# A pipelined decoder layer: setup placed in the order of first use, loop orders and stages set anew

## What was changed

Setup pieces are moved behind operations of the first tiles: the rope transposes behind the first transpose of x, the copies of the rope table from ScalarE to VectorE, the split of w_v behind the first xnT copies and the first q product, the preparation of the feed-forward weights behind the first maximum. No engine waits for all small loads ahead of its loop any more; TensorE waits for them where it first uses them. SyncE issues w_q ahead of the rope tables and w_k behind them, loads x of the second tile ahead of w_v, and issues the small loads at once. Stages, the order of operations of each engine, and the sharing of the PSUM areas are set anew. The diff is cut; of TensorE's and VectorE's new orders it shows the operations alone.

```diff
-    LAST_STAGE = 10
+    LAST_STAGE = 9
...
-        def run(eng, body):
-            for s in range(1, LOOP_FROM):
+        def run(eng, body, first=-1):
+            for s in range(first, LOOP_FROM):
...
-        C_PROBS_T, C_ATTEND, SCORES = range(3)
-        in_slot0 = [(7, a_cpT), (7, a_coT), (3, d_sub)]
-        c_probs_t_psum = c_attend_psum = scores_psum = slot[0]
-        V, Q, PROBS_T, ATTEND = range(4)
-        in_slot1 = [(3, a_v), (2, d_q), (4, a_pT), (4, a_oT)]
-        v_psum = q_psum = probs_t_psum = attend_psum = slot[1]
-        K, C_SCORES = range(2)
-        in_slot2 = [(2, d_k), (5, d_csub)]
-        k_psum = c_scores_psum = slot[2]
-        X2_T, OUT, FFN, X1_T, C_Q = range(5)
-        in_bank0 = [(9, a_x2T), (5, d_x1), (9, a_f), (5, a_x1T), (5, a_cq)]
-        x2_psum = out_psum = ffn_psum = x1_psum = c_q_psum = bank[0]
-        X_T, C_K, C_V, C_OUT = range(4)
-        in_bank1 = [(2, a_xT), (5, a_ck), (6, a_cv), (7, d_x2)]
-        x_psum = c_k_psum = c_v_psum = c_out_psum = bank[1]
+        SCORES, Q, C_ATTEND = range(3)
+        in_slot0 = [(2, d_sub), (0, d_q), (5, a_coT)]
+        scores_psum = q_psum = c_attend_psum = slot[0]
+        PROBS_T, C_SCORES, V = range(3)
+        in_slot1 = [(3, a_pT), (4, d_csub), (1, a_v)]
+        probs_t_psum = c_scores_psum = v_psum = slot[1]
+        ATTEND, C_PROBS_T, K = range(3)
+        in_slot2 = [(3, a_oT), (5, a_cpT), (0, d_k)]
+        attend_psum = c_probs_t_psum = k_psum = slot[2]
+        C_V, C_Q, X2_T, OUT, FFN = range(5)
+        in_bank0 = [(5, a_cv), (4, a_cq), (7, a_x2T), (3, d_x1), (7, a_f)]
+        c_v_psum = c_q_psum = x2_psum = out_psum = ffn_psum = bank[0]
+        X1_T, X_T, C_OUT, C_K = range(4)
+        in_bank1 = [(4, a_x1T), (0, a_xT), (6, d_x2), (3, a_ck)]
+        x1_psum = x_psum = c_out_psum = c_k_psum = bank[1]
 
         def read_out(held, me, s):
 
@@ -239,7 +239,7 @@
                 tile = Tile(s.base, s.off + 1 - stage - (len(held) - 1 - me + back) // len(held))
                 if tile.exists():
                     return done, tile.n + 1
-            return rope_ready, 1
+            return (rope_ready, 1) if held is in_bank0 else (ident_loaded, 16)
...
-            sp.dma_start(w_qk[1][:], w_k).then_inc(w_in[1], 16)
+            sp.dma_start(w_qk[0][:], w_q).then_inc(w_in[0], 16)
             for table in range(2):
                 for twice in range(2):
                     sp.dma_start(rope_raw[:, table, twice, :], rope_in[table][0:SEQ, :]).then_inc(rope_loaded, 16)
-            sp.dma_start(w_qk[0][:], w_q).then_inc(w_in[0], 16)
+            sp.dma_start(w_qk[1][:], w_k).then_inc(w_in[1], 16)
+            sp.dma_start(x_in[1][:], x[P:2 * P, :]).then_inc(x_loaded[1], 16)
...
+                t1, t2, t3, t8 = (s.tile(stage) for stage in (1, 2, 3, 8))
+                if tx.exists():
+                    if not tx.looped:
+                        if tx.exists(2):
+                            sp.wait_ge(a_xn[0], tx.n - 1)
+                    sp.dma_start(x_in[tx.par][:], x[bass.ds(tx.n * P, P), :]).then_inc(x_loaded[tx.par], 16)
+                if t2.exists():
+                    if t2.exists(2):
+                        sp.wait_ge(d_x1, t2.n - 1)
+                    sp.dma_start(x_res[t2.par][:], x[bass.ds(t2.n * P, P), :]).then_inc(res_loaded[t2.par], 16)
+                if t1.exists():
+                    sp.wait_ge(d_qsin, t1.n + 1)
+                    if t1.exists(1):
+                        sp.wait_ge(g_q, t1.n)
+                    sp.sem_inc(s_to_q)
+                    swap(q_swap, q_sin, q_swapped)
+                if t1.exists():
+                    sp.wait_ge(d_ksin, t1.n + 1)
+                    if t1.exists(1):
+                        sp.wait_ge(g_k, t1.n)
                     sp.sem_inc(s_to_k)
                     swap(k_swap, k_sin, k_swapped)
...
                 if t3.exists():
...
-            step(Step(-1))
-            for i in range(3):
-                sp.wait_ge(w_in[i], 16)
+                    if t3.exists(2):
+                        sp.wait_ge(t_cv, t3.n - 1)
+                    sp.sem_inc(s_to_c)
+                    sp.dma_start(ctxT[t3.par][:], ctx_t[:, bass.ds(t3.n * P, P)]).then_inc(ctx_loaded[t3.par], 16)
+                if t8.exists():
+                    sp.wait_ge(g_y, t8.n + 1)
+                    sp.dma_start(out[bass.ds(t8.n * P, P), :], y[t8.par][:]).then_inc(y_stored[t8.par], 16)
+
             for dst, src in rest_loads:
                 sp.dma_start(dst, src).then_inc(rest_in, 16)
-            step(Step(0))
-            run(sp, step)
+            run(sp, step, 0)
...
+                t0, t1, t2, t3, t4, t5, t6, t7 = (s.tile(stage) for stage in (0, 1, 2, 3, 4, 5, 6, 7))
...
                         pe.wait_ge(rest_in, ALL_REST)
+                    mm(c_v_psum[:, 0:D], ctxT[t5.par][:], cwv[:].rearrange("p a c -> p (a c)"),
+                       start=True, stop=True).then_inc(t_cv, 1)
...
+                    transpose(x1_psum[:, 0:P], x1n[:], ident[:]).then_inc(t_x1T, 1)
...
+                    transposes(probs_t_psum, probs[:].rearrange("p h k -> p (h k)")).then_inc(t_pT, 1)
...
+                    transpose(x_psum[:, 0:P], xn[:], ident[:]).then_inc(t_xT, 1)
...
+                        pe.wait_ge(rope_loaded, 4 * 16)
+                        for table in range(2):
+                            last = transpose(bank[0][:, table * SEQ:(table + 1) * SEQ],
+                                             rope_raw[:, table, :, :].rearrange("p a d -> p (a d)"), ident[0:SEQ, 0:SEQ])
+                        last.then_inc(rope_turned, 1)
...
+                    mm(c_q_psum[:, 0:P], cwq[:], x1nT[:], start=True, stop=True).then_inc(t_cq, 1)
...
                     scores().then_inc(t_s, 1)
...
+                    attend(t3).then_inc(t_o, 1)
...
+                    pe.wait_ge(a_cq, t4.n + 1)
                     cross_scores().then_inc(t_cs, 1)
...
+                    mm(c_out_psum[:, 0:D], coT[:], cwo[:], start=True, stop=True).then_inc(t_cout, 1)
...
+                    transpose(x2_psum[:, 0:P], x2n[:], ident[:]).then_inc(t_x2T, 1)
...
+                    transposes(c_probs_t_psum, cprobs[:].rearrange("p h k -> p (h k)")).then_inc(t_cpT, 1)
...
+                        pe.wait_ge(rest_in, ALL_REST)
...
+                    out_proj(t3).then_inc(t_out, 1)
...
+                        pe.wait_ge(rest_in, ALL_REST)
...
+                    mm(c_k_psum[:, 0:P], cwk[:], ctxT[t3.par][:], start=True, stop=True).then_inc(t_ck, 1)
...
+                    projection_t(q_psum, w_qk[0], xnT[t0.par]).then_inc(t_q, 1)
...
+                    mm(ffn_psum[:, 0:D], x2nT[:], fw[:], start=True, stop=True).then_inc(t_ffn, 1)
...
+                    projection(v_psum, t1).then_inc(t_v, 1)
...
+                    projection_t(k_psum, w_qk[1], xnT[t0.par]).then_inc(t_k, 1)
...
+                    pe.wait_ge(*read_out(in_slot0, C_ATTEND, s))
...
+                        pe.wait_ge(a_cpT, t5.n + 1)
...
+                    cross_attend().then_inc(t_co, 1)
...
+                    if not t1.exists(1):
+                        act.wait_ge(w_in[2], 16)
+                        copy(wv_hi[:], w_v[:]).then_inc(act_setup, 1)
+                        act.wait_ge(mask_loaded, 16)
+                        act.wait_ge(ident_loaded, 16)
+                        copy(ident_bf[:], ident[:])
+                        copy(mask_bf[:], mask[:]).then_inc(act_setup, 1)
...
-            act.wait_ge(rope_turned, 1)
-            copy(rope_c[:], bank[0][:, 0:SEQ])
-            copy(rope_s[:], bank[0][:, SEQ:2 * SEQ]).then_inc(rope_ready, 1)
-            step(Step(-1))
-            act.wait_ge(w_in[2], 16)
-            copy(wv_hi[:], w_v[:]).then_inc(act_setup, 1)
-            copy(ident_bf[:], ident[:])
-            act.wait_ge(mask_loaded, 16)
-            copy(mask_bf[:], mask[:]).then_inc(act_setup, 1)
-            step(Step(0))
-            act.wait_ge(rest_in, ALL_REST)
...
                     times(k_sin, k_psum, rope_s).then_inc(d_ksin, 1)
...
                     times(k_cos, k_psum, rope_c).then_inc(d_k, 1)
...
+                    reduce(nmean[0][:], mv[0][:, 0:1], AX_X, ALU.add, negate=True).then_inc(d_nm[0], 1)
...
+                        dve.wait_ge(rope_turned, 1)
+                        nc.vector.tensor_copy(rope_c[:], bank[0][:, 0:SEQ])
+                        nc.vector.tensor_copy(rope_s[:], bank[0][:, SEQ:2 * SEQ]).then_inc(rope_ready, 1)
...
                     nc.vector.reciprocal(cinv[:], csum[:]).then_inc(d_cinv, 1)
...
+                    dve.wait_ge(x_loaded[t0.par], t0.landed)
+                    nc.vector.bn_stats(stats[0][:], x_in[t0.par][:]).then_inc(d_stats[0], 1)
...
+                    reduce(pmax[:], by_head(scores_psum[:], SEQ), AX_X, ALU.max).then_inc(d_max, 1)
...
+                        dve.wait_ge(rest_in, ALL_REST)
+                        ts(fw[:], fw_raw[:], 0.0, 2.0, ALU.is_ge, ALU.mult).then_inc(fw_doubled, 1)
```

(247 more changed lines are left out.)

287 lines of the change are left out of this document (63 added, 224 removed).

## The computation

```python
# attention: D = 128, 16 heads of 64
qkv = jnp.einsum('bse,ef->bsf', x, W_qkv)
q = rotary_embedding(q, seq_len, HEAD_DIM)
k = rotary_embedding(k, seq_len, HEAD_DIM)
scores = jnp.einsum('bqhd,bkhd->bhqk', q, k) * scale
scores = jnp.where(mask, scores, NEG_INF)
weights = jax.nn.softmax(scores, axis=-1)
out = jnp.einsum('bhqk,bkhd->bqhd', weights, v)
return jnp.einsum('bsf,fe->bse', out, W_out)
...
# cross-attention: 16 heads of 8
qh = (q @ Wq.T + bq).reshape(B, Nq, H, D).transpose(0, 2, 1, 3)
kh = (k @ Wk.T + bk).reshape(B, Nkv, H, D).transpose(0, 2, 1, 3)
vh = (v @ Wv.T + bv).reshape(B, Nkv, H, D).transpose(0, 2, 1, 3)
attn = jax.nn.softmax(jnp.einsum('bhqd,bhkd->bhqk', qh, kh) * scale, axis=-1)
out = jnp.einsum('bhqk,bhkd->bhqd', attn, vh)
return out @ Wo.T + bo
...
# feed-forward
w = (weights >= 0.0).astype(x.dtype) * 2.0 - 1.0
y = jnp.einsum('bsi,oi->bso', x, w)
y = y * scale + bias
y = jnp.clip(y, -MAX_VAL, MAX_VAL)
...
x = x + _L0_attn_ref(_layernorm(x, axis=-1), L0_attn_W_qkv, L0_attn_W_out)
x = x + _L0_xattn_ref(_layernorm(x, axis=-1), ctx_1024, ctx_1024, ...)
x = x + _L0_ffn_ref(_layernorm(x, axis=-1), L0_ffn_weights, L0_ffn_scale, L0_ffn_bias)
```

## Baseline

| | before |
|---|---|
| time, median of 3 runs | 988.21 us (988.15 to 988.46) |
| profiled execution: time, span | 987.84 us, 986.0 us |
| TensorE matmul busy | 936.9 us (95%) |
| TensorE weight load busy | 846.4 us (86%) |
| VectorE busy | 879.4 us (89%) |
| GpSimd busy | 805.6 us (82%) |
| ScalarE busy | 715.2 us (73%) |
| mean granted TensorE clock | 0.988 |

### Profiler output for the unedited kernel

How to read it: one execution, slowest core, us unless ns; L and a number is a source line. 1 busy time by engine, 2 the same in 40 slices (tenths; PEclk the granted TensorE clock), 3 DMA queues, 4 the chain that set the end, 5 groups by cost and what they waited for, 6 DMA issues and landing times.

```text
span 986.0 us, 45696 instructions
## 1 busy us (share of the span) xinstructions
PE 936.9 (95%) x18882; PEld 846.4 (86%) x18882; DVE 879.4 (89%) x1476; ACT 715.2 (73%) x1542; POOL 805.6 (82%) x967
## 2 busy tenths in 40 slices
PE   1799999999999999999999999999999999999975
PEld 1788888899899899989989998999999899989863
DVE  1789999989999999999999999999999999999862
ACT  2167777778778777877787787778778777877773
POOL 1567888888898889888888988898898889888764
PEclk9899999999999999999999999999999999999996
DMA  3444334334333433443343334334343433433300
GB/s 121 102 100 101 88 82 99 88 80 101 89 92 86 106 81 86 100 95 89 82 106 82 90 94 100 86 80 106 85 93 88 106 80 84 102 93 88 86 16 15
DMA packets 64403, 87.45 MB, mean 89 GB/s; under 512 B 13536, under 2 KB 47456, under 8 KB 64352
## 3 DMA queue, kind: packets, MB, share of 16 engines
q1 hardware_dynamic: 64352, 86.73, 37.2%
HBM read 15.37 MB, written 4.19 MB: 20 GB/s over the span
## 4 chain that ended last, share of the span: by engine, by line
PE 90%; DMA 2%; SPq 2%; POOL 2%; issue 2%; ACT 1%; DVE 1%; POOLq 0%; ACTq 0%; DVEq 0%
PE slot L342 23%; PE bank L383 11%; PE slot L407 11%; PE slot L391 6%; PE slot L376 6%; PE slot L367 6%; PE slot L400 5%; PE slot L348 3%; PE slot L349 3%; PE slot L350 3%; PE bank L476 3%; PE slot L357 2%; PE bank L416 2%; PE bank L434 2%; PE bank L465 1%
## 5 line engine op out<-in xcount | busy, mean ns | idle before, releaser
L342 PE MATMUL slot<-xnT,w_qk 128*128 128x128 f32 x2048 | 243.7, 278 | 3.6 <-ACT v L584 3.1
L342 PEld LDWEIGHTS slot<-xnT,w_qk 128*128 128x128 f32 x2048 | 238.1, 195 | 4.8 <-ACT v L584 3.9
L823 POOL TENSOR_TENSOR cprobs<-cexps,cinv 128x1024 f32<-128x1024 f32 x64 | 121.8, 1903 | 68.5 <-DVE cinv L660 65.1
L781 POOL TENSOR_TENSOR qT<-q_cos,q_swap 128x1024 f32<-128x1024 f32 x64 | 152.0, 2376 | 9.5 <-DMA q_swap<-q_sin 7.3
L798 POOL TENSOR_TENSOR kT<-k_cos,k_swap 128x1024 f32<-128x1024 f32 x64 | 151.7, 2371 | 0.7 <-DMA k_swap<-k_sin 0.7
L787 POOL TENSOR_TENSOR probs<-exps,pinv 128x1024 f32<-128x1024 f32 x64 | 122.1, 1907 | 12.7 <-DVE pinv L690 12.7
L383 PE MATMUL bank<-wo,oT 128*128 128x128 f32 x1024 | 124.8, 275 | 0.0
L383 PEld LDWEIGHTS bank<-wo,oT 128*128 128x128 f32 x1024 | 119.4, 192 | 0.0
L771 POOL TENSOR_TENSOR rstd<-veps,neg_half 128x1 f32<-128x1 f32 x192 | 105.6, 550 | 15.0
L594 ACT ACTIVATE ck_j<-bank,cbk_j,jmask 128x128 f32<-128x128 f32 x256 | 97.0, 467 | 0.0
L570 ACT COPY oT<-slot 128x1024 f32<-128x1024 f32 x64 | 64.9, 1014 | 34.2 <-PE slot L376 34.2
(11 more groups left out here) (92 smaller groups left out, 2287.3 us busy)
## 6 DMA issues: line engine op xcount, KB each, us to landing
q_swap<-q_sin SPq DMA_DIRECT2D x256, 128.0 KB, 2.4
k_swap<-k_sin SPq DMA_DIRECT2D x256, 128.0 KB, 2.3
x_in<-in_x SPq DMA_DIRECT2D x64, 64.0 KB, 1.7
x_res<-in_x SPq DMA_DIRECT2D x64, 64.0 KB, 1.9
ctxT<-in_ctx_t SPq DMA_DIRECT2D x64, 64.0 KB, 1.8
out_y<-y SPq DMA_DIRECT2D x64, 64.0 KB, 1.8
w_qk<-in_w_k SPq DMA_DIRECT2D x1, 512.0 KB, 3.9
w_qk<-in_w_q SPq DMA_DIRECT2D x1, 512.0 KB, 3.8
```

Source lines behind the costliest of these rows:

```text
L342: last = mm(cols, w[:, pair * P:(pair + 1) * P], xT[:], start=True, stop=True)
L781: tt(qT[:], q_cos[:], q_swap[:], ALU.add).then_inc(g_q, 1)
L823: tt(cprobs[:], cexps[:], for_heads(cinv, SEQ), ALU.mult).then_inc(g_cprobs, 1)
```

## Measured

The edit cost 35.5% of the run time.

The kernel takes 1338.11 us (median; 1336.55 to 1342.02) against 988.34 us before: a ratio of 1.3551, with an interval of 1.3518 to 1.3585. The prediction was 978 us. The profiled execution took 1337.23 us, with a span of 1335.4 us.

The account below looks back on a forecast made before the run. TensorE was taken to bound the loop, which would keep 14.32 us per tile, with the drain unchanged and some 10 us kept from the fill: 988.2 - 10.2 = 978 us, with a range of 969 to 985.

Parts of the forecast that it names:

- The step of the prediction that failed: In the loop: TensorE keeps 14.32 us per tile, as no matmul is removed, if the new order never makes it wait.
- that product at about 15 us: In the fill: VectorE's first q product comes at about 15 us instead of 25.06, so some 10 us are kept.
- The check of the areas: In the loop: scratch areas that held four products now hold three, and VectorE's q and k products fit between the fills.
- The way named as the strongest to a slower time: Cross-attention product: TensorE waits 0.3 us for q_cos in each of 64 tiles, 19 us, giving 997 us; chance of slower 0.08.
- The gain in the fill: Ahead of the loop: first Q projection starts at 8 to 9 us, 12 to 13 earlier; some 10 us are kept.
- The drain: After the last K projection: what TensorE still owes is about the same in both orders, so this part should stay.

## Looking back

### Why the prediction was wrong

**Main cause of the measured outcome: one load's place on SyncE's queue against its reader's place in VectorE's step.** The new orders put VectorE's statistics on the next x tile at the front of its step, and the load of that tile behind the k swap's issues and the y store on SyncE's queue, which wait for VectorE and GpSimd. VectorE stood still for 5.2 us per tile (103.3 us in 20 tiles), the period went from 14.32 to 20.47 us, and the kernel to 1338.11 us. With the load moved between the two swaps, and no compute engine's order changed, it took 990.33 us; with the queue left alone and only the statistics some 6 us later in VectorE's step, 989.96 us. Either end of the pair repairs it. The new order had shortened the load's lead over its reader from some 19 us (an estimate from the trace and the code) to 1.83 us.

**How the loss was made up.** With the y store alone moved behind the x load the kernel took 1269.34 us and 4.1 us of the stall stayed. In this order of removal about 69 us belong to the store ahead of the load, and 279 us (1269 to 990) to the k swap, with its wait for VectorE and its four issues, and the ctxT load; these were not separated. TensorE's half of the story is a consequence: of 6.15 us more per tile 3.66 are its idleness and 2.49 its matmuls taking longer, at a granted clock of 0.88 in the mean; with the stall repaired the clock was 1.00 in the same window.

**The step of the prediction that failed** is that the loop would keep 14.32 us a tile, as the same matmuls and enough free PSUM areas were there; it took 20.47 us, because VectorE waited 5.2 us a tile for its x load. The count of the work was right (18882 matmuls both times), but the check covered only PSUM areas and VectorE's products. SyncE's queue, which executes no arithmetic and shows as busy nowhere, was looked at in the fill alone: there the prediction did see that the third x tile's load stands behind other issues and VectorE's statistics ahead of the q product, and it forecast that product at about 15 us; it came at 16.58. The same two places recur in every looped step, and that was not followed. The check of the areas was partial as well: it names the area that went from four products to three, but another went from two to three. That did no harm that shows: with the load moved, TensorE is busy for 397.82 of 400 us.

**The way named as the strongest to a slower time**, that TensorE would wait for VectorE's q_cos ahead of the cross-attention product and the kernel take 997 us, did not occur: no wait of that product is among those of the window from 480 to 880 us.

**The gain in the fill: direction right, size too large.** The first Q projection was forecast at 8 to 9 us instead of 21.27 and came at 7.53. But with the setup part alone (without the rope pieces) in the old orders, the kernel took 982.81 us, 5.6 us less than before, not 10. The 12.3 us won ahead of the first Q projection were down to 4.6 at the first output projection: TensorE waited 5.59 us for the split of w_v and then ran projections at a clock of 0.53 in the window from 20 to 30 us (6.34 us for the second tile's Q and K, 3.84 before). The two repaired kernels agree: the last matmul of their last K projection starts at 925.5 and 923.1 us against 922.8 before, and less the 7 us by which their steps are longer, the fill is some 5 and 7 us shorter (an estimate).

**The rest of the missing gain.** Repaired, the new orders take 990 us, 7.5 us more than the setup alone in the old ones. In their traces the period is 14.46 against 14.32 us, which is some 7 us over 52 looped steps. Steps of 14.35 and 14.59 us alternate, and in the trace 0.21 of the 0.24 us between them stand at the start of every second step of TensorE. A turn of the loop, one pass of its body, is two steps. A kernel with four steps a turn shows that gap at none of the boundaries inside a turn, but it took 1099.04 us for another reason, so no time confirms that the turn is the cause. The drain, forecast to stay, grew little: from the start of the last K matmul to the end 986.0 - 922.8 = 63.2 us before and 991.4 - 925.5 = 65.9 in the kernel with the load between the swaps.

### What to carry to other kernels

When orders are set anew in a software pipeline, walk the DMA-issuing queue like an engine: for each load write down which issue ahead of it waits longest, and for its reader the earliest moment it asks. Here a load that waited for nothing itself inherited every wait ahead of it; put such a load ahead of issues that wait for the very engine that will read it, or give it a step of lead. A setup gain is to be read where the loop takes over, not at the first matmul: of the 12.3 us that the setup part alone won there, 4.6 were left at the first output projection.

### What the runs showed of the hardware that was not expected

- A loop body twice as long cost 109 us (1099.04 against 990.33). With four steps per turn TensorE stood 50.1 / 11 = 4.6 us in the mean at a turn, which makes 59 us over 13 turns, and matmuls right behind such a stop took about twice as long (a group of eight 1.71 us, 0.87 elsewhere). Instruction packets went from 33 to 169; that the fetches cause the stops is argued from their number, not tested. The extra packets hold (2.77 - 0.54) MB / 136 = 16.4 KB each. The Trainium skill, "Runtime: NRT & Kernel Launch", section "Instruction fetch mechanics", says that instructions are refilled in blocks of 16 KiB (256 instructions), that TensorE's instruction memory is 2048 instructions, and that a taken branch to a target outside the current window of two blocks forces a fetch before execution goes on. The trace agrees with the block's size. 18882 / 64 = 295 matmuls and as many weight loads a step are 1180 instructions for two steps and 2360 for four. By the 2048 the first body fits and the second doesn't, and the traces go with that. By a window of two blocks neither would fit, but 33 packets in 26 turns leave no room for fetching a body of 1180 instructions at each turn; here the measurement decides for the larger figure.
- A stall of VectorE was paid twice: TensorE's idleness (3.66 us a tile) was followed by matmuls at a lower granted clock (0.88 in the mean, 2.49 us a tile). The output projection's matmuls took 376 ns in the mean after the change and 275 before.
